# Cross-attention and top-1 mixture of experts: the second bias and the residual leave the end of an expert tile

**Profiler page.** The page is one execution under the profiler, slowest core; times in us unless marked ns, Lnnn a source line. Parts: engine busy times, 40 slices in busy tenths (PEclk is TensorE's granted clock), DMA queues, the critical chain, the costliest instruction groups (busy, mean ns, idle before and its releaser), DMA issues.

```text
span 118.3 us, 3282 instructions
## 1 busy us (share of the span) xinstructions
PE 95.0 (80%) x1061; PEld 64.7 (55%) x1061; DVE 77.2 (65%) x311; ACT 56.8 (48%) x159; POOL 67.5 (57%) x138
## 2 busy tenths in 40 slices
PE   0497998588999998999978789555988999999800
PEld 0263644255455554656555556342337999999800
DVE  3456678878758677789888349988535566764510
ACT  2463453830753846465677554334105665747400
POOL 5398869600686666684788697466300246454560
PEclk9999999999999999999999999955589999999975
DMA  2936416333476784998999800001166777910010
GB/s 80 256 86 154 116 40 158 93 72 95 104 291 204 254 260 155 407 327 245 355 336 346 279 26 23 0 28 46 49 155 160 214 230 146 243 34 24 2 50 9
DMA packets 22689, 18.18 MB, mean 154 GB/s; under 512 B 2402, under 2 KB 19716, under 8 KB 22672
## 3 DMA queue, kind: packets, MB, share of 16 engines
q1 hardware_dynamic: 21040, 16.44, 46.7%
q0 software_dynamic: 640, 1.07, 2.7%
q10 hardware_dynamic: 992, 0.46, 1.5%
HBM read 9.36 MB, written 5.72 MB: 127 GB/s over the span
## 4 chain that ended last, share of the span: by engine, by line
PE 50%; DVE 24%; issue 7%; POOL 6%; ACT 4%; DMA 3%; ACTq 2%; DVEq 0%; POOLq 0%
PE bank L1107 10%; PE bank L1117 8%; DVE nmx L690 8%; PE bank L965 5%; PE bank L949 5%; PE bank L972 5%; PE bank L953 4%; DMA wk_s<-in_L_xattn_W_k_dram 3%; PE bank L1040 2%; PE bank L932 2%; POOL pt L463 2%; DVE xn L741 1%; PE bank L1005 1%; PE bank L1008 1%; PE bank L1057 1%
## 5 line engine op out<-in xcount | busy, mean ns | idle before, releaser
L463 POOL TENSOR_SCALAR_AFFINE_SELECT pt<-pt 128x512 f32<-128x512 f32 x32 | 20.2, 630 | 15.3 <-ACT pt L575 15.0
L575 ACT ACTIVATE pt<-bank 128x512 f32<-128x512 f32 x32 | 18.4, 597 | 17.4 <-PE bank L1008 17.4
L690 DVE TENSOR_REDUCE nmx<-bank 128x4 f32<-128x512 f32 x32 | 21.3, 686 | 7.3 <-PE bank L953 7.3
L493 POOL DMA_INDIRECT out_dram<-work_room,gt x12 | 11.8, 984 | 19.3 <-DVE work_room L864 19.0
L627 ACT ACTIVATE work_room<-bank,b1t 128x128 f32<-128x128 f32 x48 | 13.7, 368 | 14.4 <-PE bank L1107 14.4
L949 PE MATMUL bank<-maskS,identb 128*128 128x512 bf16 x32 | 11.0, 384 | 3.6 <-DVE nmx L690 3.6
L965 PE MATMUL bank<-pt,vaug 128*32 128x128 f32 x256 | 13.1, 284 | 0.6 <-ACT osb L588 0.5
L479 POOL DMA_INDIRECT rows_out<-rows,slot x8 | 8.2, 1024 | 4.2 <-issue 1.8
L972 PE MATMUL bank<-maskS,identb 128*128 128x512 bf16 x31 | 10.3, 487 | 0.1
L1005 PE MATMUL bank<-nmT,select_h 64*128 64x128 bf16 x128 | 8.9, 217 | 0.6 <-ACT pt L575 0.6
L1107 PE MATMUL bank<-xsT,w1t 128*128 128x128 f32 x64 | 8.6, 277 | 1.0 <-DVE xsT L853 1.0
(11 more groups left out here) (137 smaller groups left out, 209.5 us busy)
## 6 DMA issues: line engine op xcount, KB each, us to landing
rows_out<-work_room SPq DMA_DIRECT2D x8, 528.0 KB, 4.3
w1t<-in_L_ffn_W_dram SPq DMA_DIRECT2D x8, 256.0 KB, 5.6
w2t<-in_L_ffn_W_dram SPq DMA_DIRECT2D x8, 256.0 KB, 6.0
keys_room<-in_L_ffn_W_dram SPq DMA_DIRECT2D x8, 256.0 KB, 3.7
keys_room<-kpart SPq DMA_DIRECT2D x24, 64.0 KB, 2.1
qst<-qpart SPq DMA_DIRECT2D x21, 64.0 KB, 2.0
xt<-in_x_dram SPq DMA_DIRECT2D x4, 128.0 KB, 3.5
b2t<-in_L_ffn_b_dram SPq DMA_DIRECT2D x1, 512.0 KB
```

Of the source, the lines that this page charges most:

```text
L463: link(nc.gpsimd.affine_select(out=pt[:, n % 4, :, :], in_=pt[:, n % 4, :, :], compare_op=ALU.is_gt, fill=0.0, base=0, pattern=[[0, G], [1 ...
L493: nc.gpsimd.indirect_dma_start(out=od, out_offset=bass.IndirectOffsetOnAxis(ap=gt[:, t, R_ID:R_ID + 1].bitcast(U32), axis=0), in_=fin[:, t ...
L575: nc.scalar.activation(flat(pt[:, n % 4, :, :]), bT[n % 2][:, :], ACT.Exp, scale=SCALE).then_inc(exp_ok, 1)
L690: nc.vector.tensor_reduce(nmx[:, b, g * G:(g + 1) * G], bS[u % 2][:, :].rearrange("p (h j) -> p h j", h=G), AX_X, ALU.max, negate=True).th ...
```

**Old kernel.**

| what | value |
|---|---|
| median of 3 runs | 120.28 us (120.07 to 121.43) |
| profiled execution, its own time | 120.25 us |
| its span, first to last instruction | 118.3 us |
| granted TensorE clock, mean of the span | 0.939 |
| PE busy | 95.0 us (80%) |
| VectorE busy | 77.2 us (65%) |
| ScalarE busy | 56.8 us (48%) |
| GpSimd busy | 67.5 us (57%) |
| expert tiles, first W1 product to the last store's issue | 88.28 to 114.91 us |

**Computes.**

```python
x = x + attention(layernorm(x), ctx)                # (8, 128, 128), f32
def ffn(x):                                         # input: layernorm(x)
    gate_scores = softmax(einsum('btd,de->bte', x, Wg) + bg)
    top1_mask = one_hot(argmax(gate_scores), 8)
    top1_weight = sum(gate_scores * top1_mask)      # one number for each token
    h = silu(einsum('btd,edh->bteh', x, W1) + b1)   # 128 -> 512
    o = einsum('bteh,ehd->bted', h, W2) + b2        # 512 -> 128
    return sum(o * top1_mask[..., None], axis=2) * top1_weight
x = x + ffn(layernorm(x))
```

**Patch.** The two VectorE operations at a tile's end were `yb = bY + b2` and then `fin = yb * w + residual`. Now `yb = b2 * w + residual` is computed by `add_bias(t)` one turn of the loop earlier, and `fin = bY * w + yb` reads PSUM directly. TensorE's wait for the release of `bY` moves from `yb_ok` to `fin_ok`.

```diff
+            def add_bias(t):
                 if t == 0:
                     dve.wait_ge(bias_e_in, 32)
+                if t >= E:
+                    dve.wait_ge(w_in[t], 48)
+                if t >= 2:
+                    dve.wait_ge(fin_ok, t - 1)
+                nc.vector.scalar_tensor_tensor(yb[:, t % 2, :], b2t[:, t, :], gt[:, t, R_W:R_W + 1], gt[:, t, 0:D],
+                                               ALU.mult, ALU.add).then_inc(yb_ok, 1)
+
+            def finish(t):
+                dve.wait_ge(yb_ok, t + 1)
                 dve.wait_ge(down_ok, t + 1)
-                nc.vector.tensor_tensor(yb[:, t % 2, :], bY[t % 2][:, 0:D], b2t[:, t, :], ALU.add).then_inc(yb_ok, 1)
-                dve.wait_ge(yb_ok, t + 1)
                 if t >= FR:
                     dve.wait_ge(stored[t % FR], 16 * (t // FR))
-                nc.vector.scalar_tensor_tensor(fin[:, t % FR, :], yb[:, t % 2, :], gt[:, t, R_W:R_W + 1], gt[:, t, 0:D],
+                nc.vector.scalar_tensor_tensor(fin[:, t % FR, :], bY[t % 2][:, 0:D], gt[:, t, R_W:R_W + 1], yb[:, t % 2, :],
                                                ALU.mult, ALU.add).then_inc(fin_ok, 1)
...
                     if t + 1 < end:
                         transposed(t + 1)
+                    if t < end:
+                        add_bias(t)
                     if t > first:
                         finish(t - 1)
...
                         if u >= 2:
-                            pe.wait_ge(yb_ok, u - 1)
+                            pe.wait_ge(fin_ok, u - 1)
```

More of the change, by code:

```diff
@@ L853, in transposed @@
                 nc.vector.tensor_copy(xsT[:, t % 2, :], bX[t % 2][:, 0:P]).then_inc(xsT_ok, 1)
-            def finish(t):
+            def add_bias(t):
                 if t == 0:
                     dve.wait_ge(bias_e_in, 32)
+                if t >= E:
[6 more added lines that the diff above has]
+                dve.wait_ge(yb_ok, t + 1)
                 dve.wait_ge(down_ok, t + 1)
-                nc.vector.tensor_tensor(yb[:, t % 2, :], bY[t % 2][:, 0:D], b2t[:, t, :], ALU.add).then_inc(yb_ok, 1)
-                dve.wait_ge(yb_ok, t + 1)
                 if t >= FR:
                     dve.wait_ge(stored[t % FR], 16 * (t // FR))
-                nc.vector.scalar_tensor_tensor(fin[:, t % FR, :], yb[:, t % 2, :], gt[:, t, R_W:R_W + 1], gt[:, t, 0:D],
+                nc.vector.scalar_tensor_tensor(fin[:, t % FR, :], bY[t % 2][:, 0:D], gt[:, t, R_W:R_W + 1], yb[:, t % 2, :],
                                                ALU.mult, ALU.add).then_inc(fin_ok, 1)
```

**Predicted.** The prediction took TensorE to set the pace in the tile loop, with VectorE's finish and GpSimd's stores counting at the end. Its sum was 120.28 - 0.33 - 0.16 = 119.79, called 119.8 us, range 119.5 to 120.3.

**Outcome.** Run time went down by 0.52%.

The kernel after takes 119.91 us (median of 16 runs, 119.69 to 120.51), the one before 120.38 us (16 runs, 120.07 to 121.43). The ratio is 0.9948, 95% interval 0.9928 to 0.9968 (the two medians alone would give 0.9961): it is faster by 0.4 to 0.9 us, and 0.47 us by the medians. The profiled execution of after took 120.33 us with a span of 118.4 us, so no faster than the one of before (120.25 and 118.3 us). So the change is read from the loop's beginning on.

What follows compares the result with a forecast made beforehand.

Steps and rivals of the forecast that it cites:

- TensorE sets the pace in the loop: Tile loop: TensorE's products run back to back, so VectorE work added or removed mid-loop costs nothing; it counts at the end.
- The last store is tied to the one before it: Kernel end: tile 10's store can move forward by up to 0.5 us; the last store follows at GpSimd's 1.28 us pace.
- The operation from PSUM costs what the one from SBUF did: Tile finish: the new operation reading PSUM was assumed to cost the same 0.35 us as the old one from SBUF.
- The end comes 0.33 us earlier: Kernel end: the first finishing operation, 0.33 us from its start to the second's, goes, so the end comes 0.33 us earlier.
- One slow W1 group goes back to its 0.89 us, 0.16 us: Mid-loop: a sooner finish lets VectorE's copy end sooner, so the W1 group of 1.05 us should lose 0.16 us.
- The new wait of TensorE costs nothing: Tile loop: TensorE's new wait is for something done a whole tile earlier; no cost was counted for it.
- The new operation would delay one finish that nobody waits for: Mid-loop: the new operation, about 0.35 us, falls into VectorE's idle time; where it doesn't fit, it delays an unawaited finish.
- The other side: Tile loop: slow PSUM operand or copies pushed back, 0.15 us for each of twelve tiles, giving 121.6 us; chance of slower 0.04.

**Why the prediction was right, but for a fifth of one term.**

The change took 0.47 us off by the medians (120.38 to 119.91 us, ratio 0.9948 with 0.9928 to 0.9968). The forecast was 119.8 us, 0.49 less than before, in a range from 119.5 to 120.3. The main cause: the finish of the second-last tile, number 10, is one operation instead of two, and the last two stores both hang on it. That gave 0.27 us. Another 0.16 us came from one late copy in mid-loop.

**TensorE sets the pace in the loop.** Right. From tile 2 on, and but for one slow W1 group in the kernel before, W1 groups, transposes and W2 groups follow one another at 0.89, 0.11 and 0.89 us in both kernels. With the operation ahead done twice per tile, twelve operations of 0.34 us more, the stretch from the first W1 product to tile 10's W2 products was 21.80 us, as without them.

**The last store is tied to the one before it.** Right. GpSimd starts the two stores 1.28 to 1.29 us apart, so the last tile's own finish has slack. With the new finish on tile 11 alone nothing was gained (first W1 product to last store 25.65 us, as before; ratio of the times 1.0001). On tile 10 alone it gave 0.28 us (25.37 us).

**The operation from PSUM costs what the one from SBUF did.** Right: 351 ns against 352 before, both for 128 x 128 in f32; the operation ahead, which reads SBUF alone, took 343 ns. The Trainium skill, page "VectorE: DVE Perf Modes", section "The TRN2 errata — SBUF-src ops pay a fixed extra latency per instruction", lists 58 fixed cycles for SBUF to SBUF and 120 for PSUM to SBUF. By that an estimate is 62 / 0.96 GHz = 65 ns more for the one from PSUM; the trace does not show it, and the measurement decides.

**The end comes 0.33 us earlier.** This is the term that was mis-sized: it was 0.27 us. The first of two operations, 0.33 us from its start to the second's, did go. But the one that is left starts 0.99 us after the tile's first W2 product, and its predecessor started at 0.93. The prediction took the start as unchanged. The reason is the order in which the waits are written. The finish used to wait for one thing, the W2 products; now it waits for the early bias sum as well, and from tile 4 on for a store. The trace of the change has a separate wait instruction in VectorE's queue ahead of each of the twelve finishes ("DVEq" is that queue), and for tiles 4 to 11 it lasted 0.79 to 1.25 us: the long wait for the W2 products was in it, and not on the operation. With the W2 products waited for first and nothing else changed, these instructions lasted 0.05 us, the operation started at 0.93 us, and the end shrank from 3.42 to 3.36 us. That the start is later because of the PSUM operand, an effect of the same size as the 65 ns above, is ruled out by this run: it has the same operand. The Trainium skill, page "Advanced Engine Details and Errata", section "Sequencer Loop", says that the sequencer puts an engine instruction into a queue, that the instruction waits for its semaphore's readiness, and that more instructions can be queued meanwhile. The traces fit with that: in one case the operation itself waits for the W2 products, in the other it has yet to follow a separate instruction. What the 0.06 us consists of, no run here shows.

The trace of before had this number already. Its tile 0 has two waits ahead of the first finishing operation, and with them a separate wait instruction (L859, at 92.2 us); that operation started 1.00 us after the tile's first W2 product. Tile 1, with one wait and no such instruction, started it after 0.93 us. From the chain of waits and VectorE's timeline of the kernel before:

```profile
91.24 0.89 PE bank L1117 x8
...
93.13 0.89 PE bank L1117 x8
```

```profile
92.24 0.29 DVE L860 TENSOR_TENSOR work_room<-bank,b2t 128x128 f32<-128x128 f32 x1 [0.67 <-PE bank L1117]
...
94.06 0.29 DVE L860 TENSOR_TENSOR work_room<-bank,b2t 128x128 f32<-128x128 f32 x1 [0.56 <-PE bank L1117]
```

**One slow W1 group goes back to its 0.89 us, 0.16 us.** Right. Before, VectorE had tile 5's finish in two operations and then the late tiles' bias reduction, so its copy for tile 8's W1 products ended at 103.32 us, and the weights were loaded at 103.40, 0.08 us later. In the kernel after, the copy ends 0.19 us before the weight load that needs it. Counted from the first W1 product the copy ends 0.28 us sooner, not the 0.33 us of the forecast, as this finish too starts 0.99 us after its W2 products instead of 0.93; that was still enough for the 0.16 us. VectorE's and TensorE's weight-load rows, before and after, with the copy first in each:

```profile
103.04 0.28 DVE L853 COPY xsT<-bank 128x128 f32<-128x128 f32 x1
...
103.40 0.97 PEld L1107 LDWEIGHTS bank<-xsT,keys_room 128*128 128x128 f32 x8
```

```profile
103.31 0.28 DVE L853 COPY xsT<-bank 128x128 f32<-128x128 f32 x1
...
103.78 0.97 PEld L1117 LDWEIGHTS bank<-xsT,keys_room 128*128 128x128 f32 x8
```

With the new finish on tiles 0 to 9 only, the group took 0.89 us; on tile 10 or 11 only, it stayed at 1.05 to 1.06. It was expected of the finish of tile 5, the one just ahead of that turn. The run shortened ten finishes together, so that tile 5's alone is enough is argued from the trace of before: VectorE was idle for 0.60 us, waiting for TensorE, just ahead of this finish, so no earlier one could hold it up, and the next finish comes only behind the copy. The finish's first operation and the reduction, before:

```profile
101.65 0.29 DVE L860 TENSOR_TENSOR work_room<-bank,b2t 128x128 f32<-128x128 f32 x1 [0.60 <-PE bank L1117]
...
102.49 0.39 DVE L880 TENSOR_REDUCE b1t<-b1sel 128x28 f32<-128x224 f32 x1
```

**The new wait of TensorE costs nothing.** Right: the kernels with only one new tile had that wait too, and their loop took 21.95 and 21.96 us, as before.

**The new operation would delay one finish that nobody waits for.** It did not even do that. In the turn with the reduction the finish came 0.99 us after its W2 products began (104.14 - 103.15 us), like the others.

**The other side did not come.** The forecast's way to a slower kernel, 0.15 us more for each of twelve tiles, needed a dear PSUM operand or late copies; neither was there.

Of the time that the change takes off, 0.43 us is seen in the traces; the interval of the times, 0.4 to 0.9 us, holds it but can't say more. That the medians differ by 0.47 us, so close to the forecast 0.49, is in part luck. So is the nearness of 119.8 to 119.91 us: the forecast started from 120.28 us, the median of 3 runs, where that of 16 runs was 120.38.

**What to carry to other kernels.**

In a loop where another engine sets the pace, work moved off the end of a tile counts mainly for the tile on which the last chain hangs. Where the last two transfers are issued by an engine with a pace of its own, that can be the second-last tile, as here. In mid-loop the same work is free as long as the engine's turn has idle time; look for the one turn that has none. When an operation waits for several semaphores, see in the queue's rows whether the wait that ends last sits on the operation itself. Here it did when it was written first, and that was worth 0.06 us.

**What the runs showed of the hardware.**

The granted TensorE clock falls in each profiled execution from 2.4 to 1.2 GHz (1.00 to 0.50 in the rows) some microseconds before the tile loop, in a stretch where TensorE is only partly busy (0.39 to 0.65 us of the microsecond in which it fell, in the rows below), but not at the same place of the same work. Windows of 1 us (columns: window, length, busy time and count of PE, PEld, DVE, ACT and POOL, granted clock, DMA share, GB/s) of the kernel before, of after, and of the one with the new finish for tile 10 alone:

```profile
75.00:76.00 1.00, 0.40 (x3) 0.43 (x4) 0.94 (x9) 0.83 (x4) 0.00 (x0) 1.00 0.00 0
76.00:77.00 1.00, 0.65 (x4) 0.41 (x5) 1.00 (x9) 0.27 (x1) 0.91 (x1) 0.75 0.00 0
77.00:78.00 1.00, 0.54 (x6) 0.48 (x6) 0.98 (x12) 0.05 (x1) 0.62 (x2) 0.50 0.27 84
```

```profile
75.00:76.00 1.00, 0.39 (x3) 0.37 (x2) 0.99 (x9) 0.82 (x4) 0.00 (x0) 0.70 0.06 16
76.00:77.00 1.00, 1.00 (x5) 0.67 (x4) 0.54 (x5) 0.01 (x1) 0.84 (x1) 0.50 0.00 0
```

```profile
77.00:78.00 1.00, 0.49 (x5) 0.28 (x5) 0.89 (x10) 0.15 (x1) 0.61 (x2) 1.00 0.22 68
78.00:79.00 1.00, 0.49 (x2) 0.18 (x1) 0.98 (x10) 0.31 (x3) 0.46 (x1) 0.64 0.00 0
```

The three executions in which it fell between 75 and 76 us began the tile loop at 88.68 to 88.83 us, the other four, in which it fell between 76 and 79 us, at 88.09 to 88.28 us. So two executions of equal work differ by up to 0.74 us before the loop, more than the whole change brings, and a comparison of two whole profiled executions would have shown this change as no gain. The Trainium skill, page "TensorE: Matmul & The Clock Gate", section "What's actually happening", says that the chip's watch over TensorE's activity is free-running and does not start again with the kernel, so that the point at which the clock changes varies with where the first matmul lands. The seven traces agree in that the point varies; but theirs is a fall and not the rise after the first matmuls, and by the mean clocks of the rows it lay between about 75.4 and 78.3 us. An earlier fall and a later start of the loop go together in all seven traces; that the one causes the other was not tried by itself.
